# Routed experts: downward products from rounded high and low parts

### What does this kernel compute?

```python
# T = 2048 tokens, D = 128, F = 256, 8 experts
for _ in range(2):
    zn = _rmsnorm(z, norm_w)
    x = zn.reshape(T, D)
    combine = _combine_weights(x, w_macro, w_micro)
    h = silu(einsum('td,efd->tef', x, w1))      # upward
    y = einsum('tef,edf->ted', h, w2)           # downward
    mixed = einsum('ted,te->td', y, combine)
    z = z + mixed.reshape(B, S, D)
```

### What does the change do?

The downward product is made of F32R matmuls as well. `ht` becomes two buffers that lie in the shared tile `g.xt`; a new tile `hs` holds, for two steps, a rounded high part (copied by ScalarE) and a low part (activated value minus high part; the first half of F by GpSimd, the second by VectorE). The second weights are split in the same way once per stage into `w2s`. A downward product is then 4 token tiles x 2 halves x 3 part products = 24 F32R matmuls of 128 columns. `z` lies in the shared buffer `g.xn`. GpSimd's closing adds to the stream are put among its new work.

```diff
--- before.py
+++ after.py
@@ -1618,7 +1618,6 @@
             tile_stats.finish(dve)
 
 
-HBUF = 3
 PART_PRODUCTS = (0, 0), (0, 1), (1, 0)
 
 
@@ -1628,7 +1627,7 @@
     with ExitStack() as ctx:
         t = lambda n, s, d=F32: ctx.enter_context(nc.sbuf_tensor(name + n, s, d))
         s = lambda n: nc.alloc_semaphore(name + n)
-        z = t("z", [P, NT, P])
+        z = g.xn
         norm = Norm(nc, g, ctx, name + "ln", g.x, z, None, then_eps=RMS_EPS)
         ps = g.ps
         N = LOOPS * NC
@@ -1643,11 +1642,13 @@
         best, bsum, uv = t("best", [P, 4, NGRP]), t("bsum", [P, 4, NGRP]), t("uv", [P, 4, NGRP])
         first = t("first", [P, 4, NGRP])
         comb = t("comb", [P, 2, 4, NGRP, EG])
-        ht = t("ht", [P, HBUF, NXC, BANK])
+        ht = g.xt[:, :].rearrange("p (j f s) -> p j f s", j=2, f=NXC)
+        hs, w2s = t("hs", [P, 2, 2, NXC, BANK], F32R), t("w2s", [P, 2, NEX, NXC, P], F32R)
         x_high, xs_ready = s("x_high"), s("xs_ready")
         squared, rstd, scaled, turned, xt_ready, routed = s("squared"), s("rstd"), s("scaled"), s("turned"), s("xt_ready"), s("routed")
         shifted, exped, step, combined = s("shifted"), s("exped"), s("step"), s("combined")
         up, h_ready, down, added, closed = s("up"), s("h_ready"), s("down"), s("added"), s("closed")
+        h_high, h_low0, h_low1, w_high, w_low = s("h_high"), s("h_low0"), s("h_low1"), s("w_high"), s("w_low")
         STEPS = 25
         block = ctx.enter_context(nc.Block())
         tiles = lambda n: range(4 * (n % NC), 4 * (n % NC) + 4)
@@ -1659,9 +1660,17 @@
         SCALE_STEPS = 1 + RSQRT_STEPS
         scaled_at = lambda n: SCALE_STEPS * (n - NC + 1)
 
+        def low_h(engine, k, f, done):
+
+            if k >= 2:
+                engine.wait_ge(down, k - 1)
+            engine.wait_ge(h_high, k + 1)
+            engine.tensor_tensor(hs[:, k % 2, 1, f, :], ht[:, k % 2, f, :], hs[:, k % 2, 0, f, :].bitcast(F32), ALU.subtract).then_inc(done, 1)
+
         @block.tensor
         def _(pe):
             mm = lambda o, l, r, a=True, z=True: pe.matmul(o, l, r, start=a, stop=z)
+            PRODUCTS = [(f, hp, wp) for f in range(NXC) for hp, wp in PART_PRODUCTS]
 
             def turn(n):
                 pe.wait_ge(scaled, 4 * n + 4)
@@ -1692,16 +1701,21 @@
 
             def downs(k):
                 n, e = divmod(k, NEX)
-                pe.wait_ge(h_ready, k + 1)
+                pe.wait_ge(h_high, k + 1)
+                pe.wait_ge(h_low0, k + 1)
+                pe.wait_ge(h_low1, k + 1)
                 if k >= 2:
                     pe.wait_ge(added, 4 * (k - 1))
                 for i in range(4):
-                    for f in range(NXC):
-                        last = mm(ps[:, 4 + k % 2, P * i:P * i + P], ht[:, k % HBUF, f, P * i:P * i + P], g.e_w2[:, e, f, :], f == 0, f == NXC - 1)
+                    for m, (f, hp, wp) in enumerate(PRODUCTS):
+                        last = mm(ps[:, 4 + k % 2, P * i:P * i + P], hs[:, k % 2, hp, f, P * i:P * i + P], w2s[:, wp, e, f, :],
+                                  m == 0, m == len(PRODUCTS) - 1)
                 last.then_inc(down, 1)
 
             turn(0)
             route(0)
+            pe.wait_ge(w_high, 1)
+            pe.wait_ge(w_low, 1)
             for k in range(N * NEX + 2):
                 n, e = divmod(k, NEX)
                 if k < N * NEX:
@@ -1738,13 +1752,19 @@
                 act.wait_ge(shifted, n + 1)
                 act.activation(ex[:, :, :], ex[:, :, :], ACT.Exp).then_inc(exped, 1)
 
+            act.copy(w2s[:, 0, :, :, :], g.e_w2[:, :, :, :]).then_inc(w_high, 1)
             keep_xt(0)
             for k in range(N * NEX):
                 n, e = divmod(k, NEX)
                 act.wait_ge(up, k + 1)
-                if k >= HBUF:
-                    act.wait_ge(down, k - HBUF + 1)
-                act.activation(ht[:, k % HBUF, :, :], ps[:, 2 * (k % 2):2 * (k % 2) + 2, :], ACT.Silu).then_inc(h_ready, 1)
+                if k >= 2:
+                    act.wait_ge(h_low0, k - 1)
+                    act.wait_ge(h_low1, k - 1)
+                act.activation(ht[:, k % 2, :, :], ps[:, 2 * (k % 2):2 * (k % 2) + 2, :], ACT.Silu).then_inc(h_ready, 1)
+                if k >= 2:
+                    act.wait_ge(down, k - 1)
+                act.wait_ge(h_ready, k + 1)
+                act.copy(hs[:, k % 2, 0, :, :], ht[:, k % 2, :, :]).then_inc(h_high, 1)
                 if k == 0:
                     exps(0)
                 if NC <= n + 2 < N and e == AT_SQ:
@@ -1865,6 +1885,8 @@
             low_x(0)
             for _ in apply_steps(1):
                 pass
+            dve.wait_ge(w_high, 1)
+            dve.tensor_tensor(w2s[:, 1, :, :, :], g.e_w2[:, :, :, :], w2s[:, 0, :, :, :].bitcast(F32), ALU.subtract).then_inc(w_low, 1)
             shift(0)
             for _ in combine_steps(0):
                 pass
@@ -1878,6 +1900,9 @@
                     low_x(n + 1)
                 if n + 1 < N and e == AT_SHIFT:
                     shift(n + 1)
+                for j in (0, 1) if k == 0 else (k + 1,):
+                    if j < N * NEX:
+                        low_h(dve, j, 1, h_low1)
                 at_once = 0 if e < AT_SCALE[0] else 1 if e in AT_SCALE else 2
                 dve.wait_ge(combined, n + 1)
                 if n < NC and e == 0:
@@ -1906,8 +1931,12 @@
                 xc = g.x[:, 4 * c:4 * c + 4, :]
                 pool.tensor_tensor(xc, xc, z[:, 4 * c:4 * c + 4, :], ALU.add).then_inc(closed, 1)
 
-            for c in range(NC):
-                close(c)
+            for k in range(N * NEX):
+                low_h(pool, k, 0, h_low0)
+                n, e = divmod(k, NEX)
+                if n > (LOOPS - 1) * NC and e == 3:
+                    close(n - (LOOPS - 1) * NC - 1)
+            close(NC - 1)
 
 
 def store_output(nc, g, out, stored):
```

### What did one profiled run look like?

How to read it: one execution, slowest core, us unless ns; L and a number is a source line. 1 busy time by engine, 2 the same in 40 slices (tenths; PEclk the granted TensorE clock), 3 DMA queues, 4 the chain that set the end, 5 groups by cost and what they waited for, 6 DMA issues and landing times. The chain is left out here.

```text
span 1181.5 us, 26604 instructions
## 1 busy us (share of the span) xinstructions
PE 1036.3 (88%) x9866; PEld 757.2 (64%) x9866; DVE 741.4 (63%) x2351; ACT 614.9 (52%) x1200; POOL 189.6 (16%) x373
## 2 busy tenths in 40 slices
PE   3797977999969558999999778899999879999996
PEld 2475834556648347999999544333344469999996
DVE  7897346886263555665565558999982265555543
ACT  2454452577734325455544255777778744545441
POOL 3233423444101000000000113221141000000000
PEclk9898987999989788999999888999999989999998
DMA  4205037110050200000000065010000000000001
GB/s 99 33 2 147 1 113 241 57 32 6 4 148 1 71 1 1 1 1 1 1 2 1 10 203 167 4 56 3 4 5 4 2 1 1 1 1 1 1 1 36
DMA packets 51507, 43.35 MB, mean 37 GB/s; under 512 B 6155, under 2 KB 48632, under 8 KB 51384
## 3 DMA queue, kind: packets, MB, share of 16 engines
q1 hardware_dynamic: 48312, 40.86, 11.6%
q0 software_dynamic: 3072, 0.80, 0.3%
HBM read 26.18 MB, written 14.02 MB: 34 GB/s over the span
## 5 line engine op out<-in xcount | busy, mean ns | idle before, releaser
L1889 DVE SCALAR_TENSOR_TENSOR r_z<-ps,r_comb,r_z 128x128 f32<-128x128 f32 x512 | 159.3, 342 | 170.2 <-issue 136.9
L1664 PEld LDWEIGHTS ps<-e_w,r_ht 128*128 128x128 f32 x2048 | 247.7, 192 | 10.9
L1664 PE MATMUL ps<-e_w,r_ht 128*128 128x128 f32 x2048 | 248.5, 275 | 0.0
L1747 ACT ACTIVATE r_ht<-ps 128x1024 f32<-128x1024 f32 x128 | 129.7, 1023 | 178.1 <-PE ps L1664 176.2
L1664 PE MATMUL ps<-r_xs,e_w 128*128 128x512 f32 x768 | 212.7, 413 | 0.0
L1451 DVE TENSOR_REDUCE cb_mx<-ps 128x2 f32<-128x256 f32 (+2 forms) x192 | 172.7, 952 | 11.2 <-PE ps L1174 9.7
L1664 PEld LDWEIGHTS ps<-r_xs,e_w 128*128 128x128 f32 x768 | 137.8, 193 | 23.5
L1438 ACT ACTIVATE cb_pt<-ps 128x512 f32<-128x512 f32 (+2 forms) x192 | 85.4, 503 | 46.7 <-PE ps L1174 46.0
L1174 PE MATMUL ps<-ks,qs 61*128 61x160 bf16 (+6 forms) x672 | 98.7, 311 | 1.8 <-DVE cb_mx L1451 1.2
L1907 POOL TENSOR_TENSOR x<-x,r_z 128x512 f32<-128x512 f32 x8 | 10.2, 1269 | 549.8 <-DVE r_z L1889 549.8
L1174 PE MATMUL ps<-qs,ks 64*128 64x128 bf16 (+4 forms) x840 | 95.1, 273 | 3.1 <-ACT cb_pt L1438 2.5
(11 more groups left out here) (324 smaller groups left out, 1687.9 us busy)
## 6 DMA issues: line engine op xcount, KB each, us to landing
f_w<-in_L_ffn_w SPq DMA_DIRECT2D x16, 512.0 KB, 7.6
qs<-scratch SPq DMA_DIRECT2D x64, 96.0 KB, 2.4
ks<-scratch SPq DMA_DIRECT2D x64, 96.0 KB, 2.4
scratch<-ab_mixed SPq DMA_DIRECT2D x8, 384.0 KB, 3.2
scratch<-cb_mixed SPq DMA_DIRECT2D x8, 384.0 KB, 3.4
scratch<-ab_mixed SPq DMA_DIRECT2D x8, 256.0 KB, 3.6
scratch<-cb_mixed SPq DMA_DIRECT2D x8, 256.0 KB, 3.4
x<-n_L_attn_a_hidden_states SPq DMA_DIRECT2D x4, 256.0 KB, 4.0
```

What stands on the lines that cost most here:

```text
L1664: mm = lambda o, l, r, a=True, z=True: pe.matmul(o, l, r, start=a, stop=z)
L1747: act.activation(ht[:, k % HBUF, :, :], ps[:, 2 * (k % 2):2 * (k % 2) + 2, :], ACT.Silu).then_inc(h_ready, 1)
L1889: dve.scalar_tensor_tensor(z[:, ti, :], ps[:, 4 + k % 2, P * i:P * i + P], comb[:, n % 2, i, e // EG, e % EG:e % EG + 1], z[:, ti, :], ALU ...
```

### What were the times without the change?

| | |
|---|---|
| time, median of 3 runs | 1185.79 us (1184.51 to 1186.12) |
| profiled execution, its own time | 1183.25 us |
| its span | 1181.5 us |
| PE busy | 1036.3 us (88%) |
| PE weight loads busy | 757.2 us (64%) |
| DVE busy | 741.4 us (63%) |
| ACT busy | 614.9 us (52%) |
| POOL busy | 189.6 us (16%) |
| chain that ended last | PE on L1664 16%, all others 2% and less |
| granted TensorE clock, 1000 to 1100 us | 1.00 |

### What happened to the run time?

Run time went up by 12.2%.

The changed kernel takes 1329.1 us (median of 4 runs, 1325.27 to 1338.39) against 1185.95 us before: ratio 1.122, 95% interval 1.116 to 1.129, so slower by 143 us. Its profiled execution has a span of 1330.6 us, 149.1 us more than before.

The account below looks back on a forecast made before the run. The prediction took TensorE, paying a weight load per downward matmul record, to bound the routed stages: 1186 + 122 (products) + 6 (weight split) = about 1314 us. It named 1312 us, range 1270 to 1430.

Parts of the forecast that it names:

- That the time of a record is its weight load, not its columns: Downward product, routed stages: the 128x128 weight load sets the 121 ns per record, as router products with 12 columns also take.
- That rounding makes no load cheaper: Downward product: loads of rounded weights (189 ns) look no shorter than those of fp32 (192 ns).
- The size of a record, 121 ns, and +122 us from it: Downward product: 24 x 121 = 2.9 us against 1.95 us, +0.95 us, times 128 expert steps = +122 us.
- the durations of the two products, 1.95 and 1.64 us: TensorE, per expert step: 1.95 us on downward and 1.64 us on upward products, without a gap.
- The figure of 273 ns for an upward matmul: Upward product: 1.64 / 6 = 273 ns per 512-column record, some 60 ns over the 213 ns of its columns.
- That the added vector work stays off the path: Routed stages: work added to ScalarE, GpSimd and VectorE stays under the new 4.5 us step; operands are needed two steps later.
- 6 us were forecast for both heads: Each stage's start: splitting the second weights before the first upward product adds some 3 us per stage, +6 us.
- That the vector engines have slack: Routed stages: TensorE is the bound, while ScalarE, VectorE and GpSimd have slack.
- The other side, about 1140 us: Downward product: rounded loads of about 60 ns hide behind matmuls, 1.55 us per product, stages lose 51 us; faster 0.15.
- The upper side, about 1400 us: Downward product: rounded matmuls may run slower per column at 128 columns than at 512, at 150 ns each; slower overall 0.83.
- The sum named 1314 us: Whole kernel: 1186 + 122 for downward products + 6 for splitting the second weights = about 1314 us.

### Why was the prediction right, and where it missed?

The main cause first: a downward product became 24 matmuls with a weight load each, where 8 plain fp32 matmuls had made 16 load-and-multiply records in the profile, and here each record of either kind takes 111 ns, the time of its 128-column weight load. That is 0.89 us more in each of the 128 expert steps. TensorE bound the routed stages before and bound them after. The kernel before with 24 rounded matmuls per downward product, and nothing else of the change but one rounding of the second weights per stage, took 1297.8 us, 111.5 us more than before on the same chip; that is the larger part of the 143 us. The rest stands at each stage's head, its first steps: a new wait for VectorE, and matmuls at half speed.

- **That the time of a record is its weight load, not its columns: right.** With 64 moving columns instead of 128 the expert step stayed at 4.07 us at full clock; with 64 weight columns it fell to 2.88 us. The Trainium skill, page "TensorE: Matmul & The Clock Gate", section "LDWEIGHTS (loading the stationary operand)", gives a load as its columns divided by 1.2 in ns. For 128 columns that makes 107 ns, an estimate from its figure. The trace agrees within 4 ns: the step of 24 rounded records less that of 16 is 4.07 - 3.18 = 0.89 us for 8 records, 111 ns each.
- **That rounding makes no load cheaper: right.** With the low part of the activated values left out of the products, 16 rounded records per step gave a step of 3.18 us, as 16 plain ones did before.
- **The size of a record, 121 ns, and +122 us from it: 8 us too much.** It came from a group's busy time divided by its records. Whole steps give 111 ns, so the steady loss is 33.85 - 26.75 = 7.1 us per chunk of 8 steps, +114 us in 16 chunks. The prediction also took the durations of the two products, 1.95 and 1.64 us, as if they stood one behind the other. They overlap: a step was 3.18 us, not 3.59, and the new one is 4.07 us, not 4.5. The figure of 273 ns for an upward matmul, 60 ns over its columns, was too high for that reason: 3.18 us less 16 x 0.111 us leaves 1.40 us for six, 234 ns each.
- **That the added vector work stays off the path: right in the steady steps, wrong at the heads.** TensorE was busy for 252.6 of 253 us in the middle of the first stage, though GpSimd's subtraction took 1.49 us on the mean and not 1.27. But the prediction looked at the work per step and not at the order of each engine's queue. Only 6 us were forecast for both heads, for the split of the weights. That wait came to 2.25 us per stage, 4.5 us in all, near the forecast: ScalarE's copy of 1.90 us ran while TensorE had nothing to do, and only VectorE's subtraction of 2.28 us was waited for. What was missing: VectorE's first low part stands behind the whole chain of small operations for the first mixing weights, and the first downward product, which needed nothing of VectorE before, now waits for it, 6.33 us and 6.58 us; after that TensorE ran part of its next products at half speed. The profiled routed stages grew by 75.4 and 71.8 us; beyond 114 us for the steps that is 33 us. Of these, 17.4 us are the four waits, and some 14 us the half-speed stretches behind them (the first two downward products of the first stage took 5.35 and 5.21 us instead of 2.79); the last 2 us are not assigned. With the first low part moved ahead of the mixing weights the kernel took 1317.2 us, 12 us less than with the change as it is. Both long waits were gone then, but the first stage gained 12.0 us and the second 2.1 us, since in the second the clock fell again, behind waits of 0.69 and 1.37 us. So the waits are VectorE's order, as shown; that they bring the low clock is shown for the first head only.
- **That the vector engines have slack: true only under the longer step.** With the plain products put back and all the vector work and waits kept, the kernel took 1254.6 us, 70 us more than before. By its trace, once per chunk an activation starts only behind ScalarE's table loads, and activation, copy and GpSimd's subtraction (1.02, 1.05 and 1.78 us) then outlast the 3.18 us steps, so that TensorE waits up to 1.46 us for GpSimd. So the two costs hide in each other: products alone +111.5 us, vector work and waits alone +69.8 us, both +143 us and not 181.
- **The other side, about 1140 us, with rounded loads of some 60 ns hidden behind short matmuls: refuted** by the 4.07 us step. **The upper side, about 1400 us, with 150 ns for each rounded matmul: refuted** by the 111 ns of a record.

The sum named 1314 us and the median was 1329.1 us: 8 us too much for the products, and some 23 us too little for the heads (29 us against 6). The two misses have opposite signs, so the forecast came closer than its terms; that is luck. Why the half-speed stretch went with the idle time at one head and not at the other stays open.

### What carries over to other kernels?

Before fp32 products are split into rounded parts, count weight loads: with 128 moving columns, and with 64, each extra rounded matmul here cost a full 111 ns load, and three parts were 24 loads against 16. In the 512-column upward product a rounded matmul takes 234 ns, an estimate from the step above, which is more than a load. There the columns can cover the load; that rounded parts beat plain fp32 there was not measured. And when a product gets a new input from an engine with a long queue, look at the queue's order at the stage's first steps: put what the product waits for ahead of what only the adds need, as one moved line gave 12 us here, nearly all of it in one of the two stages.

### What did the runs show of the hardware that was not expected?

- **With half the moving columns the clock fell; with half the weight columns it did not.** With 64 moving columns instead of 128, all else the same and TensorE busy for 70.0 of the 70 us from 490 to 560 us, the granted clock there was 0.80; in the changed kernel it was 1.00 from 490 to 743 us. The kernel took 1366.4 us, 37 us more, though its step at full speed was the same 4.07 us. With 64 weight columns and all 128 moving ones the clock was 1.00 from 490 to 650 us, though TensorE was busy for only 140.8 of the 160 us. The windows view, with 64 moving columns first and with 64 weight columns second:

```profile
490.00:560.00 70.00, 70.00 (x430) 65.04 (x429) 40.94 (x140) 36.33 (x46) 19.14 (x14) 0.80 0.01 1
...
490.00:650.00 160.00, 140.76 (x1395) 119.12 (x1395) 141.00 (x492) 118.04 (x149) 67.74 (x47) 1.00 0.01 2
```

- **The same wait cost clock in one kernel and none in two others.** Each of three kernels has twelve waits of 1.43 to 1.46 us for GpSimd. With 16 rounded matmuls per downward product, the next upward product took 2.51 to 2.87 us behind six of the twelve, and 1.60 to 1.62 us behind the others. With 8 plain matmuls (16 records) it took 1.63 or 1.64 us behind all twelve, and with 24 rounded matmuls of 64 weight columns 1.60 to 1.62 us behind all twelve. So it is not the rounding alone. The first two kernels took 1271.6 and 1254.6 us, with mean granted clocks of 0.918 and 0.939 and equal steps of 3.18 us. The Trainium skill, page "TensorE: Matmul & The Clock Gate", section "What's actually happening", says that the throttled state is the default and that activity releases it. The six slow products behind idle time fit that; the thirty waits without one show that the idle time alone does not decide it. What does was not isolated: the kernel with plain products differs from the one with 16 rounded ones in a third buffer for the activated values as well.
